# Attention projections: tokens in three 32-column tiles with weights streamed 512 wide, and one weight ring of 16 slots

**Profile.** How to read it: one execution, slowest core, us unless ns; L and a number is a source line. 1 busy time by engine, 2 the same in 40 slices (tenths; PEclk the granted TensorE clock), 3 DMA queues, 4 the chain that set the end, 5 groups by cost and what they waited for, 6 DMA issues and landing times.

```text
span 738.9 us, 7966 instructions
## 1 busy us (share of the span) xinstructions
PE 527.4 (71%) x3266; PEld 203.9 (28%) x3266; DVE 92.2 (12%) x220; ACT 47.7 (6%) x108; POOL 6.2 (1%) x20
## 2 busy tenths in 40 slices
PE   0999999789666756685578666666668556866664
PEld 0999987423101101030013111210113001310020
DVE  3473061510000000000000000000000000000000
ACT  1211122100000000000000000000000000000000
POOL 1100000000000000000000000000000000000000
PEclk9999999899987877769776879887777887688988
DMA  8947999999999999999999999999999999999996
GB/s 332 420 185 310 421 422 420 390 409 401 420 422 421 421 422 420 423 421 423 421 422 422 422 423 420 423 421 422 422 422 422 422 422 421 423 422 422 422 422 244
DMA packets 41690, 298.97 MB, mean 405 GB/s; under 512 B 5012, under 2 KB 5012, under 8 KB 5318
## 3 DMA queue, kind: packets, MB, share of 16 engines
q1 hardware_dynamic: 41232, 298.60, 97.7%
q10 hardware_dynamic: 408, 0.09, 0.1%
q0 software_dynamic: 32, 0.04, 0.0%
HBM read 298.32 MB, written 0.39 MB: 404 GB/s over the span
## 4 chain that ended last, share of the span: by engine, by line
DMA 54%; PE 24%; SPq 16%; issue 4%; DVE 1%; POOL 0%; ACT 0%; DVEq 0%; POOLq 0%
DMA ring<-in_w 54%; SPq L269 15%; PE bank L701 10%; PE bank L826 5%; PE bank L712 4%; PE bank L854 2%; PE bank L810 1%; PE bank L846 1%; PE bank L720 0%; PE bank L765 0%; SPq L285 0%; PE bank L783 0%; PE bank L746 0%; PE bank L799 0%; PE bank L732 0%
## 5 line engine op out<-in xcount | busy, mean ns | idle before, releaser
L826 PE MATMUL bank<-ring,xT 128*32 128x512 f32 x1008 | 169.7, 772 | 93.2 <-DMA ring<-in_w 92.8
L854 PE MATMUL bank<-ring,koT 128*32 128x512 f32 x1024 | 156.5, 717 | 69.6 <-DMA ring<-in_w 63.0
L826 PEld LDWEIGHTS bank<-ring,xT 128*32 128x32 f32 x1008 | 24.8, 123 | 230.7 <-DMA ring<-in_w 207.5
L854 PEld LDWEIGHTS bank<-ring,koT 128*32 128x32 f32 x1024 | 26.0, 120 | 182.8 <-DMA ring<-in_w 140.7
L846 PE MATMUL bank<-x_s,sc 128*96 128x512 f32 x64 | 44.2, 779 | 12.9 <-DVE x_s L676 12.9
L701 PE MATMUL bank<-xT,ring 128*128 128x96 f32 x384 | 47.4, 288 | 0.6 <-ACT xT L350 0.6
L701 PEld LDWEIGHTS bank<-xT,ring 128*128 128x128 f32 x384 | 46.5, 203 | 2.1 <-issue 1.1
L665 DVE COPY koT<-bank 128x512 f32<-128x512 f32 x16 | 11.1, 692 | 287.4 <-PE bank L834 287.4
L676 DVE COPY x_s<-bank 128x512 f32<-128x512 f32 x16 | 11.1, 692 | 234.7 <-PE bank L854 234.7
L392 ACT ACTIVATE qvT<-bank 128x512 f32<-128x512 f32 x16 | 9.6, 597 | 421.2 <-PE bank L826 421.2
L810 PE MATMUL bank<-xT,xn 96*128 96x96 f32 x144 | 24.9, 346 | 0.6 <-DVE xT L583 0.6
(11 more groups left out here) (171 smaller groups left out, 180.8 us busy)
## 6 DMA issues: line engine op xcount, KB each, us to landing
ring<-in_w SPq DMA_DIRECT2D x254, 1024.0 KB, 26.9
ring<-in_gnn_w SPq DMA_DIRECT2D x28, 1024.0 KB, 20.1
heads<-in_w SPq DMA_DIRECT2D x2, 1024.0 KB, 14.1
x_s<-in_x SPq DMA_DIRECT2D x1, 384.0 KB, 4.3
out<-x SPq DMA_DIRECT2D x2, 192.0 KB, 2.3
cols_i<-in_cols POOLq DMA_DIRECT2D x1, 37.1 KB, 7.7
gate_w<-in_gate ACTq DMA_DIRECT2D x1, 32.0 KB, 11.8
ring<-in_rows ACTq DMA_DIRECT2D x1, 24.8 KB
```

The costliest lines, as they stand in the source:

```text
L826: last = mm(ps_h[SLOTS * j:SLOTS * (j + 1), :], xg[:, k, :], w[:, HALF * j:HALF * (j + 1)], start=(k == 0), stop=(k == W1C - 1))
L854: last = mm(ps_y[d][SLOTS * j:SLOTS * (j + 1), :], h_T[:, P * c + SLOTS * j:P * c + SLOTS * (j + 1)], w[:, j, :], start=(c == 0), stop=(c ...
```

**Timings so far.**

- time, median of 3 runs: 739.47 us (738.89 to 742.67)
- span of the profiled execution: 738.9 us
- moved by DMA: 298.97 MB, mean 405 GB/s
- TensorE matmul busy: 527.4 us (71%)
- chain of waits: DMA 54%, TensorE 24%, SyncE's queue 16%
- GB/s in the first nine of 40 slices (18.5 us each): 332 420 185 310 421 422 420 390 409
- from slice 10 to 39: 401 to 423

**Computes.**

```python
def _L0_gnn_ref(x, edge_index, edge_type, edge_type_weights, wq, bq, wk, bk, wv, bv, wiq, biq, wik, bik, wiv, biv, wo, bo):
    q = x @ wq.T + bq
    k = x @ wk.T + bk
    v = x @ wv.T + bv
    q2 = (q @ wiq.T + biq).reshape(N, H, D).transpose(1, 0, 2)
    k2 = (k @ wik.T + bik).reshape(N, H, D).transpose(1, 0, 2)
    v2 = (v @ wiv.T + biv).reshape(N, H, D).transpose(1, 0, 2)
    mask = _build_mask(edge_index, edge_type, edge_type_weights, x.dtype)
    scores = jnp.einsum('hnd,hmd->hnm', q2, k2) * scale + mask[None]
    out = jnp.einsum('hnm,hmd->hnd', jax.nn.softmax(scores, axis=-1), v2)
    return out.transpose(1, 0, 2).reshape(N, OUT_F) @ wo.T + bo
...
    for e in range(NUM_EXPERTS):
        h = jax.nn.relu(jnp.einsum('bsd,fd->bsf', x, w1[e]))
        y = jnp.einsum('bsf,df->bsd', h, w2[e])
        out = out + combine[..., e, None] * y
...
    x = x + _L0_gnn_ref(_layernorm(x, axis=-1), ...)
    x = x + _L0_ffn_ref(_layernorm(x, axis=-1)[None], L0_ffn_gate_w, L0_ffn_w1, L0_ffn_w2)[0]
```

**Modification.**

- `ring` has 16 slots instead of 20, and the two late slots in `heads` are gone. The load of chunk n now waits for the use of chunk n-16 everywhere.
- The edges' scratch (`early`) has a buffer of its own, so no load waits for the edge map. The raw indices lie in slots 0 and 1.
- All seven projections hold 32 tokens in each of three column tiles (T32, TOKENS) and move 512 columns of weights past each. A half matrix is 8 blocks of the inner dimension times 3 tiles, or 24 matmuls, in two chunks.
- The result of such a half has tokens in rows. For Q, K, Q2, K2 and V, ScalarE copies it to SBUF (`nat`), TensorE transposes it in four 96x128 pieces, and ScalarE reads those with the bias added, as it did before. This is done for ten halves; the transposes of one are placed behind the next half's matmuls, but for the last.
- The edge work uses banks 4 to 7, and the projections banks 0 to 3; the order of the edge work among the projections is changed accordingly. Experts are computed as before, with 16 slots from the first on.

```diff
--- before.py
+++ after.py
@@ -50,35 +50,28 @@
 RING = 16
-EXTRA = 4
-LATE = 2
-GSLOTS = RING + EXTRA
-SLOTS_ALL = GSLOTS + LATE
...
-CW = D // GC
+KC = KT // 2
 NGC = 7 * GC
-assert NG // 2 + 1 == GC
+T32 = 32
+TOKENS = N // T32
+NAT = 5 * 2
+assert KC * HALF == CHUNK and T32 * TOKENS == N
 
 
 def gslot(g):
 
-    return (g - (NGC - GSLOTS)) % GSLOTS
-
-
-def first_slot(c):
-
-    return c % SLOTS_ALL
+    return (g - NGC) % RING
...
-        ring = sb("ring", [P, GSLOTS * CHUNK])
+        ring = sb("ring", [P, RING * CHUNK])
...
         def slot(s, n=1):
-            if s >= GSLOTS:
-                return heads[:, (s - GSLOTS) * CHUNK:(s - GSLOTS + n) * CHUNK]
             return ring[:, s * CHUNK:(s + n) * CHUNK]
 
 
-        rows_i = slot(6, 2)[0:2, 0:EDGES].bitcast(I32)
-        early = slot(8, 4).bitcast(F16)
+        rows_i = slot(0, 2)[0:2, 0:EDGES].bitcast(I32)
+        early = sb("early", [P, 4 * EDGES], F16)
...
+        nat = sb("nat", [N, 2, HALF])
...
             sp_.dma_start(x, x_d).then_inc(x_in, 16)
             for g in range(NGC):
-                if gslot(g) == 6:
+                if gslot(g) == 0:
                     sp_.wait_ge(rows_ready, 1)
-                if gslot(g) == 8:
-                    sp_.wait_ge(map_done, NG)
-                if g >= GSLOTS:
-                    sp_.wait_ge(gnn_used, g - GSLOTS + 1)
+                if g >= RING:
+                    sp_.wait_ge(gnn_used, g - RING + 1)
                 sp_.dma_start(slot(gslot(g)), gnn_w_d[g]).then_inc(gnn_in[g], 16)
...
             for c in range(PER_JOB):
-                if c < GSLOTS:
-                    sp_.wait_ge(gnn_used, NGC - GSLOTS + c + 1)
-                elif c < SLOTS_ALL:
-                    sp_.wait_ge(pv_done, 2)
+                if c < RING:
+                    sp_.wait_ge(gnn_used, NGC - RING + c + 1)
                 else:
-                    sp_.wait_ge(chunk_used, c - SLOTS_ALL + 1)
-                expert_chunk(0, c, first_slot(c))
-            for c in range(PER_JOB):
-                before = SLOTS_ALL + c if c < AGAIN else c if c < RING else PER_JOB + c - RING
-                sp_.wait_ge(chunk_used, before + 1)
-                expert_chunk(1, c, c % RING)
-            with sp_.Fori(2, E) as e:
+                    sp_.wait_ge(chunk_used, c - RING + 1)
+                expert_chunk(0, c, c % RING)
+            with sp_.Fori(1, E) as e:
                 for c in range(PER_JOB):
                     sp_.wait_ge(chunk_used, e * PER_JOB + (c - RING + 1))
                     expert_chunk(e, c, c % RING)
...
-            banks = {Q: (2, 3), K: (4, 5), Q2: (6, 7), K2: (2, 3), V: (4, 5)}
-            outs = {Q: qvT, K: koT, Q2: q2T, V: qvT, K2: k2T}
-            for m in (Q, K, Q2, K2, V):
-                for h in range(2):
-                    act.wait_ge(gnn_used, GC * m + 2 * h + 2)
-                    for t in range(4 * h, 4 * h + 4):
-                        c = P * (t % 4)
-                        last = nc.scalar.activation(outs[m][:, t, :], bank[banks[m][t // 4]][:, c:c + N],
-                                                    ACT.Identity, bias=colb[:, m, t:t + 1])
-                    last.then_inc(proj_read, 1)
+            outs = {Q: qvT, K: koT, Q2: q2T, K2: k2T, V: qvT}
+
+            def to_rows(i):
+
+                act.wait_ge(gnn_used, 2 * i + 2)
+                nc.scalar.copy(nat[:, i % 2, :], bank[i % 4][0:N, :]).then_inc(nat_ready, 1)
+
+            def to_columns(i):
+
+                m, h = i // 2, i % 2
+                act.wait_ge(natT_done, i + 1)
+                for t in range(4):
+                    last = nc.scalar.activation(outs[m][:, 4 * h + t, :], bank[i % 4][:, P * t:P * t + N],
+                                                ACT.Identity, bias=colb[:, m, 4 * h + t:4 * h + t + 1])
+                last.then_inc(natT_read, 1)
+
+            to_rows(0)
+            for i in range(1, NAT):
+                to_rows(i)
+                to_columns(i - 1)
+            to_columns(NAT - 1)
...
+
+            def compare(g):
+
+                a, n = g * EG, min(EG, EC - g * EG)
+                dve.wait_ge(cell_done, g + 1)
+                tt(same[:, a:a + n, :], edge_bank(bank[4 + g % 4], n),
+                   cell[:, a:a + n, None].to_broadcast([N, n, N]), ALU.is_equal).then_inc(same_done, 1)
+
+            for g in range(4):
+                compare(g)
             for one_hot, end in ((dst1h, 1), (src1h, 0)):
                 step(tt(one_hot, iota16[:, None, :].to_broadcast([N, EC, N]),
                         cols16[:, end, :, None].to_broadcast([N, EC, N]), ALU.is_equal))
-            for g in range(NG):
-                a, n = g * EG, min(EG, EC - g * EG)
-                dve.wait_ge(cell_done, g + 1)
-                ins = tt(same[:, a:a + n, :], edge_bank(bank[g % 2], n),
-                         cell[:, a:a + n, None].to_broadcast([N, n, N]), ALU.is_equal)
-                ins.then_inc(same_done, 1)
+            for g in range(4, NG):
+                compare(g)
...
-            def chunk_tile(g, k):
-
-                return slot(gslot(g)).rearrange("p (k n) -> p k n", k=KT)[:, k, :]
-
-            def project_T(m, actT, out_banks, chunks=range(GC)):
-
-                for h in chunks:
-                    g = GC * m + h
+            def project(i, actT, b):
+
+                for c in range(2):
+                    g = 2 * i + c
                     pe.wait_ge(gnn_in[g], 16)
-                    for t in range(2):
-                        c = P * (2 * (h % 2) + t)
-                        for k in range(KT):
-                            last = mm(bank[out_banks[h // 2]][:, c:c + N], chunk_tile(g, k)[:, P * t:P * t + P],
-                                      actT[:, k, :], start=(k == 0), stop=(k == KT - 1))
+                    w = slot(gslot(g)).rearrange("p (k n) -> p k n", n=HALF)
+                    for kk in range(KC):
+                        k = KC * c + kk
+                        for j in range(TOKENS):
+                            last = mm(bank[b][T32 * j:T32 * (j + 1), :], actT[:, k, T32 * j:T32 * (j + 1)], w[:, kk, :],
+                                      start=(k == 0), stop=(k == KT - 1))
                     last.then_inc(gnn_used, 1)
 
-            def project(m, actT):
-
-                for h in range(GC):
-                    g = GC * m + h
-                    pe.wait_ge(gnn_in[g], 16)
-                    c = CW * (h % 2)
-                    for k in range(KT):
-                        last = mm(bank[2 + h // 2][0:N, c:c + CW], actT[:, k, :], chunk_tile(g, k), start=(k == 0),
-                                  stop=(k == KT - 1))
-                    last.then_inc(gnn_used, 1)
+            def to_columns(i):
+
+                pe.wait_ge(nat_ready, i + 1)
+                for t in range(4):
+                    last = nc.tensor.transpose(bank[i % 4][:, P * t:P * t + N], nat[:, i % 2, P * t:P * (t + 1)],
+                                               ident[0:N, 0:N])
+                last.then_inc(natT_done, 1)
...
+            def cells(groups):
+
+                for g in groups:
+                    a, n = g * EG, min(EG, EC - g * EG)
+                    if g >= 4:
+                        pe.wait_ge(same_done, g - 3)
+                    mm(bank[4 + g % 4][0:N, 0:n * N], pair16[:, :], rows16[:, a * N:(a + n) * N], start=True,
+                       stop=True).then_inc(cell_done, 1)
+
...
             pe.wait_ge(const_ready, 6)
-            transposes(xn, (0, 1), N, xT_done, xn_ready)
+            transposes(xn, (6, 7), N, xT_done, xn_ready)
+            pe.wait_ge(rows_ready, 1)
             pe.wait_ge(xT_ready, 2)
-            project_T(Q, xT, (2, 3), (0,))
-            pe.wait_ge(rows_ready, 1)
-            for g in range(NG):
-                if g % 2 == 0 and g:
-                    project_T(Q, xT, (2, 3), (g // 2,))
-                a, n = g * EG, min(EG, EC - g * EG)
-                if g >= 2:
-                    pe.wait_ge(same_done, g - 1)
-                mm(bank[g % 2][0:N, 0:n * N], pair16[:, :], rows16[:, a * N:(a + n) * N], start=True,
-                   stop=True).then_inc(cell_done, 1)
-            project_T(K, xT, (4, 5))
+            cells(range(4))
+            project(0, xT, 0)
+            cells(range(4, NG))
+            project(1, xT, 1)
+            to_columns(0)
+            project(2, xT, 2)
+            to_columns(1)
+            project(3, xT, 3)
+            to_columns(2)
+            pe.wait_ge(natT_read, 2)
+            project(4, qvT, 0)
+            to_columns(3)
+            project(5, qvT, 1)
+            to_columns(4)
+            pe.wait_ge(natT_read, 4)
+            project(6, koT, 2)
             pe.wait_ge(same_done, NG)
             pe.wait_ge(code_ready, 1)
-            pe.wait_ge(proj_read, 2)
             map_groups(range(4))
-            project_T(Q2, qvT, (6, 7), (0,))
+            to_columns(5)
+            project(7, koT, 3)
             map_groups(range(4, NG))
```

(108 more changed lines are left out.)

**Outcome.** The kernel now needs 2.2% more time.

The kernel after takes 756.65 us (median of 4 runs, 756.47 to 759.22) against 739.69 us before, a ratio of 1.0225 (95% interval 1.0202 to 1.0249): 17.0 us slower. The profiled execution has a span of 754.9 us and a time of 756.63 us, 1.7 us above the span. The two profiled spans differ by 16.0 us, 1 us less than the medians.

A forecast was written before the change was run, and what follows sets the result against it. Weight loads at 421 GB/s bound the kernel behind attention, so chunks loaded by the expert stage's start set the end. First use at 154.7, 240 chunks 597.8, latency 3.5, end 6.6 and 0.6 above span: 763 us, range 752 to 771.

The forecast's parts named there:

- The load that stopped near 50 us: Weight load ahead of the expert stage: its stall near 50 us goes, but reappears as waits for slots.
- The projections' new form: TensorE's seven projections: 0.88 us a block with three tiles, 14.1 us a matrix, against 14.46 and 13.98 us before.
- The rival in which three tiles go at the pace of instructions: Projections: 0.11 us an instruction, 0.66 us a block, 24 us more saved, about 739 us; chance of faster 0.04.
- Its other figure, 735 us: Same rival on the projections, if the transposes hide too: 735 us; chance of faster 0.04.
- one reason given for it: Projections: a 512-column instruction takes about half of a pair's 1.10 us, each tile needs two in turn, so 0.88 us.
- the stage at 153.5 us: Start of the expert stage: 153.5 us, against 142.9 us before, after projection savings, added transposes and waits.
- the first chunk used 1.2 us after the stage's start: Expert stage: first expert chunk used at about 154.7 us, and only then can chunk 44 load.
- 3.5 us for latency and small dips: Expert-stage load: 3.5 us on top of 597.8 us for 240 chunks, so the last lands at 756.0 us.
- The transposes: TensorE, behind the half projections: ten times eight transposes at 1.02 us add 10.2 us.
- The projections saved 4.0 us and not 1.6 us: TensorE's projections: five matrices gain 0.36 us each and two lose 0.1 us, 1.6 us in all.
- The waits at the last transposes: Before the expert stage: waits at the last transpose, for ScalarE's copy and its read, some 2 us.
- The time above the span: Whole run: its time is 0.6 us above its span, giving 763.2 us.

**Why the prediction was right, and the term that was mis-sized.**

The forecast was 763 us, with 752 to 771 us as the range, and slower; the kernel took 756.65 us.

**Main cause.** The end is set by how many 1 MB chunks are loaded when the expert stage starts, and the change lowered how far the load may run ahead from 22 chunks to 16. The change as a whole made the kernel 17.0 us slower (756.65 us against 739.69 us, a ratio of 1.0225). With the ring cut to 16 slots and the scratch in its own buffer, but the old projections, the kernel took 754.48 us against 740.06 us measured beside it, a ratio of 1.0203. So the memory part alone reproduces nearly all of it: 13.6 of 16.0 us of span. The new projections with the old ring took 745.31 us, 1.0066. The remaining 2.4 us of span go with the expert stage's start, which the new projections put 2.9 us later. Two slots given back to the changed kernel, with the stage's start unmoved, took 4.6 us off its span.

**One sum for all kernels.** "Stage" is the expert stage, from its first matmul. "Ahead" is how many chunks the load may run ahead of TensorE there, and the map is the edge map, for which the load waits where its scratch lies in the ring. From the stage's start to the end of the span, each kernel needs the chunks that can't be loaded ahead, at 2.49 us, plus a fixed part of about 11.5 us (the first chunk's use, the latency, the end's scatter and store):

| kernel | stage starts, us | ahead | chunks left | span, us | from stage to end, us |
|---|---|---|---|---|---|
| after | 145.85 | 16 | 240 | 754.9 | 609.1 |
| memory part alone | 142.98 | 16 | 240 | 752.5 | 609.5 |
| after, 2 late slots | 145.83 | 18 | 238 | 750.3 | 604.5 |
| new form, old ring, map at 55.6 us | 147.31 | 22 | 234 | 741.9 | 594.6 |
| new form, old ring, map at 61.0 us | 145.93 | 22 | 234 | 743.6 | 597.7 |
| before, map at 58.0 us | 142.94 | 22 | 234 | 738.9 | 596.0 |

The first four lie within 0.4 us of one line: 609.1 less 2 times 2.49 is 604.1 us, and less 6 times 2.49 it is 594.2 us. The last two lie 1.8 to 3.5 us above it, and they are the ones where the load was held longer by the edge map. The load from 145 to 150 us shows which bound held. The windows are those of the kernel before, of the new form with the old ring and the map at 61.0 us, of the same with the map at 55.6 us, and of the kernel after:

```profile
145.00:150.00 5.00, 5.00 (x36) 1.18 (x32) 3.12 (x24) 0.00 (x0) 0.00 (x0) 0.70 0.89 292
145.00:150.00 5.00, 4.62 (x23) 1.29 (x26) 3.81 (x26) 0.29 (x1) 0.00 (x0) 0.50 0.77 267
145.00:150.00 5.00, 4.62 (x31) 2.39 (x34) 2.79 (x19) 0.49 (x2) 0.00 (x0) 0.66 0.06 25
145.00:150.00 5.00, 4.62 (x23) 1.22 (x26) 3.89 (x26) 0.29 (x1) 0.00 (x0) 0.51 0.19 39
```

In the first two the load was still filling the ring when the stage began (398 and 419 GB/s from 140 to 145 us), so there the map's end, with 268 chunks behind it, is the bound that comes last, or nearly so. In the other two the ring was full and the load waited for the stage.

**The load that stopped near 50 us.** The prediction said that this stall would go and come back as waits for slots. It did. From 40 to 80 us the load rose from 261 to 417 GB/s, and from 80 to 150 us it fell from 410 to 214 GB/s; the load's one wait of 36.4 us for the map went, and its waits for the projections' slots grew from 45.9 to 103.4 us. Loading earlier is worth nothing where there is no place to put what comes next: once the ring is full, the load goes at the pace of the projections, a chunk in 3.5 us (7.00 us for two), against 2.49 us of its own. Then it stands still from the end of the last projection until the first expert chunk is used, by these two windows of the kernel after (2 and 0 GB/s in the last column; the third from the end is the granted clock):

```profile
138.00:147.00 9.00, 6.37 (x44) 5.13 (x48) 4.02 (x27) 1.50 (x3) 0.00 (x0) 0.78 0.01 2
145.85:147.80 1.95, 1.95 (x12) 0.60 (x16) 1.68 (x11) 0.00 (x0) 0.00 (x0) 0.50 0.00 0
```

**The projections' new form.** Forecast: 14.1 us a matrix, hardly different from 14.46 us (moving tokens) and 13.98 us (holding 96 tokens). Measured: 14.0 us, 7.00 us a half. The rival in which three tiles go at the pace of instructions, 0.66 us for a block of the inner dimension (two instructions for each tile) and 739 us in all, didn't come true: a block took 0.875 us (7.00 us for 8), as it does with four tiles (0.88 us). Its other figure, 735 us with the transposes hidden too, doesn't come out of its terms, since 739 less 10.2 is 729. The forecast of 0.88 us was right, but one reason given for it doesn't add up: half of the 1.10 us of a pair of 512-column instructions, twice in turn, is 1.10 us and not 0.88 us, and only the row with four tiles gave the figure. The row that does fit is in the kernel before: holding 96 tokens and moving 256 columns takes 437 ns (13.98 us for 32 matmuls), which makes an estimate of 874 ns for 512 columns. Three tiles of 32 tokens thus do no more than one tile of 96, and the tiles gave V2 and O next to nothing (13.93 and 13.97 us, against 13.98 and 14.07 us before).

The Trainium skill, in "TensorE: Matmul & The Clock Gate", section "Measured speedup vs the span model", lists a speedup of 2.38 for three column tiles with 512 columns. Here three matmuls, each estimated at the 874 ns above, took 875 ns together, an estimated 3.0. So in a long row of float32 matmuls the trace is better than that figure, and the measurement decides. No run here has a single tile of 32 alone, and so the 3.0 stays an estimate.

**The mis-sized term.** The prediction put the stage at 153.5 us, and it came at 145.85 us. From there to the end it forecast 609.1 us (762.6 less 153.5), and the run had 609.1 us. That agreement is partly luck. The forecast had the first chunk used 1.2 us after the stage's start, and 3.5 us for latency and small dips, with no row behind the 3.5 us. In the kernel after, the first slot came back 1.95 us after the stage's start (147.8 us), at a granted clock of 0.50, and the latency and dips were 748.2 - 147.8 - 597.8 = 2.6 us. The two misses nearly cancel (4.7 us forecast, 4.6 us measured). So the net error lies ahead of the stage and in the time above the span:

- The transposes were forecast at 10.2 us, ten times 1.02 us. But the piece of 1.02 us in the chain of before holds eight transposes, which are two halves; a transpose is one record where a float32 matmul is two. A half needs four, which took 0.48 us. Nine halves on the chain took 0.35 to 0.48 us and the last one 0.49 us, 4.6 us in all: 5.6 us less than forecast.
- The projections saved 4.0 us and not 1.6 us: their pieces in the chain of waits sum to 103.7 us before and 99.7 us after. Some 1.5 us of the difference are the slow start. Before, the first chunk took 6.97 us where the next took 3.74 us (rows below); after, the first half took 8.78 us where the next took 7.00 us. The sum left that out, and its cause isn't shown. Most of the rest is that a matrix took 13.9 to 14.0 us and not 14.1 us.
- The waits at the last transposes were 1.1 us, and 2 us was forecast. Other pieces, the edge work and the routing above all, added 1.2 us.
- The time above the span is 1.7 us, and 0.6 us was forecast. That had been read off one profiled execution and the median of others; in every run on record the time is 1.7 to 1.8 us above its own span. Together: 763.2 - 7.65 + 1.1 = 756.65 us.

The first chunks in the chain of the kernel before (start us, length us, what):

```profile
18.46 6.97 PE bank L701 x32
...
25.96 3.74 PE bank L701 x32
```

**What isn't settled.** The new form has a small cost with the old ring as well (745.05 us and 1.0052 with the map at 55.6 us). It fits the later start of the stage, since there the load waited for the stage. But no run moves the stage's start alone, and in the kernel before both bounds lie within about 2 us of each other (142.9 + 594.2 = 737.1 us from the stage, 738.9 us as measured).

**What to carry to other kernels.**

When a kernel streams its weights and a stage at the front is bound by an engine, ask for the moment at which the streaming stage starts and for the bytes that may be loaded by then: here each slot was worth about its load time at the end (2.3 us with two slots given back, against 2.49 us), and the scratch and the new buffer were paid for in slots. An earlier start of a transfer counts only up to the next limit, so list all bounds (what holds a slot, how many slots, when the consumer starts) and take the latest. Splitting the held side into column tiles gained next to nothing here, where one tile could hold all of it. And count the records per operation in a row before multiplying its time.

**What the runs showed of the hardware.**

In float32, three column tiles with 512 columns each take the time of four: 0.875 and 0.88 us per block at a granted clock of 1.00 (2.4 GHz). Four 96x128 transposes in a row took 0.48 us, about 120 ns each. In the kernel after, TensorE was busy for 5.71 of the 9 us from 134 to 143 us, at a granted clock of 1.00; then the clock fell, and it was 0.50 (1.2 GHz) for the first 1.95 us of the expert stage. With a ring of 16 slots, which both kernels have from the second expert on, the load kept 421 GB/s.

In the Trainium skill, "DMA: Bandwidth & Descriptors", section "Where 436 GB/s comes from", the ceiling is put at 435 GB/s for the ports and near 358 GB/s for a core's share of HBM. This one core read weights from HBM at 421 GB/s all through the expert stage, so the second figure did not bind here.
